# First attention: row gathers issued one at a time, and the late query groups turned from the 23rd maximum on

## The chip, the cores and the metric

One Trainium2 chip, eight cores that run the same program on different rows. Core 2b and core 2b+1 make the two halves of picture b's result. The metric is the device time of the slowest core, in microseconds.

## The reference

Four stages in a row on 4 sequences of 3168 rows of 64 (56 x 56 picture positions and 32 text rows): windowed attention that makes the rows, a global attention, a mixture of experts, a second attention with a strange layout, and a second mixture. The change lies in the global attention ("first attention" here):

```python
def _L0_attn_ref(x, W_qkv, b_qkv, W_proj, b_proj):
    HEADS, HEAD_DIM = 4, 16
    qkv = jnp.einsum('bnc,oc->bno', x, W_qkv) + b_qkv
    q, k, v = ...
    attn = jax.nn.softmax(jnp.einsum('bhnd,bhmd->bhnm', q, k) * SCALE, axis=-1)
    out = jnp.einsum('bhnm,bhmd->bhnd', attn, v)
...
h = h + _L0_attn_ref(_layernorm(h, axis=-1), ...)
```

Each core needs the keys and values of three sequences, but only the queries at the positions that its later stages read.

## The kernel before

The stage is `phase_t`. It is written engine by engine, with semaphores between them.

*Making rows, keys and values.* Three sequences (batches) k = 0, 1, 2 go through 21 steps. Of each step TensorE turns the columns to rows (`forward`), the layer norm is taken, TensorE turns the result back (`back`) and projects keys and values (`keys_values`). The raw and the normalized rows of a batch are stored to DRAM (`h_rows`), the keys in three bf16 parts too (`k_parts`), and SyncE loads the parts back as a stack of 96 lanes (`keys_stack`, into `Ks`). These are large transfers; SyncE's queue holds, in this order, the row stores, key stores and key stacks of the three batches, the values' store (`v_rows`), and the stores and stacks of the queries.

*Gathers.* The rows at which queries are wanted stand in four lists p = 0 to 3 of 5, 5, 13 and 5 tiles (`TILES`) of 128 rows. GpSimd gathers them from `h_rows`, one indirect DMA for each tile: 128 rows of 512 bytes, 64 KB, into `G` (line 675). Each list waits for the row stores of its batch (`rows_gone`), and each DMA adds 16 to the list's semaphore `q_in[p]`. After list 0 GpSimd also stores and stacks the queries of list 0 (`queries_out`, `queries_stack`, lines 603 and 610).

*Queries.* Ten groups g = 0 to 9 of two to four tiles (`QG`) are turned on TensorE (`turn_queries`, line 741, which waits for all the gathers of its list), copied by ScalarE, projected (`queries`, line 748), split in three bf16 parts by ScalarE (lines 1057, 1063) and VectorE (`q_remainder`, line 923, and `q_third_part`, line 930), stored and stacked. Groups 0 and 1 (list 0) are done among the steps of the first part. The eight late groups, `LATE`, are done among the maxima: groups 2 and 3 belong to list 1, groups 4 to 7 to list 2, groups 8 and 9 to list 3.

*Maxima.* For each query tile and each of four heads the score row of 3168 keys is made in seven pieces, six of 454 keys and one of 444 (line 786), into a ring of three PSUM banks, and VectorE takes each piece's maximum (line 976). One such piece is called a maximum here, counted from 0 over tiles, heads and pieces: 28 to a full tile. The first tile's maxima wait for the stacks of list 0's queries and of batch 0's keys. The place of the late groups is counted in maxima:

```python
late_unit = lambda n: 20 + 4 * n
...
if ITEMS[n] == ("unit",) + divmod(late_unit(m), UNITS):
    if m < len(LATE):
        turn_queries(LATE[m])
    if m:
        queries(LATE[m - 1])
```

so late group n is turned just ahead of maximum 20 + 4n and projected ahead of maximum 24 + 4n; VectorE's two steps for it follow at its own maxima 24 + 4n and 28 + 4n. ScalarE has these groups in its queue in the same order ahead of the first exponential.

*Scores.* When the first two tiles have their maxima (some 64 maxima), and all ten query groups are through, the scores begin (line 804), ScalarE takes the exponentials (line 1104), TensorE multiplies by the values (line 816), and the remaining maxima run between them at an even pace.

Of the kernel before, what the change touches and what calls it, by code (L numbers as in the profile page):

```python
# [30 lines left out]
P = 128  # L31
# [448 lines left out]
def phase_t(nc, io, XH, hT, Ks, V, Qs, rows_all, G, consts, eps, later):  # L480
# [6 lines left out]
    with ExitStack() as ctx:  # L487
# [43 lines left out]
        q_in = [sem(f"q_in{p}") for p in range(len(TILES))]  # L531
# [25 lines left out]
        col0 = [sum(TILES[:p]) * P for p in range(len(TILES) + 1)]  # L557

        AT = {0: 2 * per, 1: 2 * per + 1}
        LATE = range(groups_to[0], n_qg)  # L560
        late_unit = lambda n: 20 + 4 * n


        CH_ = []
        for p in range(len(TILES)):
            t = sum(TILES[:p])
# [21 lines left out]
        def rows_gone(eng, k):  # L588
            eng.wait_ge(rows_out[0], 16 * (k + 1))
            eng.wait_ge(rows_out[1], 16 * (k + 1))  # L590
# [10 lines left out]
        def queries_out(eng, p):  # L601
            eng.wait_ge(q2_ready, groups_to[p])
            eng.dma_start(q_parts[:, :, col0[p]:col0[p + 1]].rearrange("a p n -> p a n"), qparts[p]).then_inc(q_out if p else q_out_0, 16)

        def queries_stack(eng, p):
            eng.wait_ge(q_out if p else q_out_0, 16 * max(p, 1))
            cols = slice(col0[p], col0[p + 1])
            src = q_parts[:, :, cols].rearrange("a (h d) n -> a d h n", h=G0)
            for r, pair in enumerate(PARTS):
                eng.dma_start(Qs[r * D0:(r + 1) * D0, :, cols], src[pair[0]]).then_inc(q_stacked[p], 16)  # L610

        with nc.Block() as block:  # L612
# [55 lines left out]
            @block.gpsimd  # L668
            def _(pool):

                for p, src in enumerate((h_rows[0], h_rows[1][0:P * NV], h_rows[1], h_rows[1])):
                    if p < NS:
                        rows_gone(pool, p)
                    for t in range(col0[p] // P, col0[p + 1] // P):
                        pool.indirect_dma_start(G[:, t].rearrange("p a c -> p (a c)"), None, src, bass.IndirectOffsetOnAxis(
                            ap=row_of[:, t:t + 1], axis=0)).then_inc(q_in[p], 16)
                    if p == 0:
                        queries_out(pool, 0)
                        queries_stack(pool, 0)

                pool.wait_ge(bw_done, 2 * per)
                pool.memset(Ks[ROWS:P, ORDER[-1]], 1.0).then_inc(ones_ready, 1)
                pool.wait_ge(ones_ready, 1)

                pool.wait_ge(v_out, 32)
                pool.wait_ge(pv_done, len(WIDTHS[0]) * NT)
                for h in range(G0):
                    pool.indirect_dma_start(Ks[0:ROWS, SLOT[0], h, :], None, k_parts[1], bass.IndirectOffsetOnAxis(
                        ap=k_row_of[:, h:h + 1], axis=0)).then_inc(kv_in, 16)
                pool.indirect_dma_start(V[:, SLOT[0]].rearrange("p t h e -> p (t h e)"), None, v_rows, bass.IndirectOffsetOnAxis(  # L690
                    ap=v_row_of[:, 0:1], axis=0)).then_inc(kv_in, 16)

                pool.wait_ge(o_read, 1)
                for p in range(len(TILES)):
                    pool.memset(O[:, col0[p] + sum(WIDTHS[p]):col0[p + 1]], 1.0)

            @block.tensor
            def _(pe):
# [96 lines left out]
                def scores(c, s, pair):  # L795
                    K, _, col, w = CH_[c]
                    if s == 0 and SLOT[list_of[col // P]] == ORDER[-1]:
                        pe.wait_ge(ones_ready, 1)
                    m = P if s < NT - 1 else LAST
                    g = c * NT + s  # L800
                    if g:
                        pe.wait_ge(p_full, g * 2 + pair - 1)
                    for h in (2 * pair, 2 * pair + 1):
                        last = pe.matmul(pb[0:m, h, 0:w], K[0:M0 + 3, h, s * P:s * P + m], Qs[0:M0 + 3, h, col:col + w],  # L804
                                         start=True, stop=True)
                    last.then_inc(s_full, 1)

                def product(c, s):
                    _, values, col, w = CH_[c]
                    m = P if s < NT - 1 else LAST  # L810
                    pe.wait_ge(p_full, 2 * (c * NT + s) + 2)
                    if s == 0:
                        pe.wait_ge(set_up, 2)
                        wait(pe, o_read, c)
                    for h in range(G0):
                        last = pe.matmul(pb[32 * h:32 * h + D0 + 1, 4, 0:w], values[0:m, s, h, :], prob[0:m, s % 2, h, 0:w],  # L816
                                         start=(s == 0), stop=(s == NT - 1), tile_position=(0, 32 * h))
                    last.then_inc(pv_done, 1)
# [182 lines left out]
            def _(act):  # L1001
# [94 lines left out]
                for c in range(nchunk):  # L1096
                    _, _, col, w = CH_[c]
                    for s in range(NT):
                        m = P if s < NT - 1 else LAST
                        g = c * NT + s  # L1100
                        wait(act, pv_done, g - 1)
                        for pair in range(2):
                            act.wait_ge(s_full, g * 2 + pair + 1)
                            act.activation(prob[0:m, s % 2, 2 * pair:2 * pair + 2, 0:w], pb[0:m, 2 * pair:2 * pair + 2, 0:w],  # L1104
                                           ACT.Exp).then_inc(p_full, 1)
                    act.wait_ge(pv_done, (c + 1) * NT)
                    if c == 0:
                        parts_gone(act)
                    act.activation(O[:, col:col + w], pb[:, 4, 0:w], ACT.Copy).then_inc(o_read, 1)
# [913 lines left out]
def build_program(shapes):  # L2023
# [3 lines left out]
    with ExitStack() as ctx:  # L2027
# [21 lines left out]
        with ExitStack() as attention:  # L2049
            part = lambda n, s, d=F32: attention.enter_context(nc.sbuf_tensor(n, s, d))  # L2050
            Ks = part("Ks", [P, NS, G0, N], BF16)
            V = part("V", [P, NS, NT, G0, D0 + 1])
            consts = {k: part(k, shape) for k, shape in (("wq", [C + 1, C]), ("wk", [P, P]), ("bk", [P, 1]), ("wv", [P, P]), ("bv", [P, C]), ("turn", [P, 4 * C]))}
            consts.update((k, part(k, shape, I32)) for k, shape in (("row_of", [P, QT]), ("k_row_of", [ROWS, G0]), ("v_row_of", [P, 1])))
            consts["ident"] = ident
            phase_a(nc, io, XH, hT, Ks, V, consts)
            Qs = part("Qs", [P, G0, QA], BF16)
            rows = part("rows", [P, 2 * G0 * WIDEST])
            phase_t(nc, io, XH, hT, Ks, V, Qs, rows, rows_G, consts, eps, later)
# [188 lines left out]
```

## Time and profile before

| | us |
|---|---|
| median of 3 runs (lowest, highest) | 1678.96 (1640.80, 1713.27) |
| the profiled execution | 1643.69 |
| its span on the slowest core, core 3 | 1642.1 |
| spans of cores 0 to 3 | 1629.4, 1641.1, 1630.9, 1642.1 |
| spans of cores 4 to 7 | 1613.6, 1614.3, 1617.2, 1618.1 |
| TensorE busy on core 3 | 1455.6 (89%) |
| VectorE, ScalarE, GpSimd busy | 1179.4 (72%), 983.9 (60%), 465.1 (28%) |

A profile is one execution. Times inside it count from the span's start on the core; where nothing else is said, the core is core 3. A wait is the idle time of an engine before an instruction, with the event that ended it.

### The profile page before, as it was taken

What the parts mean: (1) busy time and instruction counts of PE and PEld (TensorE: products, weight loads), DVE (VectorE), ACT (ScalarE), POOL (GpSimd) and SP (SyncE); (2) the same over time, 40 slices, a digit from 0 to 9 for tenths busy, and PEclk for the clock granted to TensorE, in tenths of its full rate; (3) what the DMA queues carried; (4) which work ended last, traced back from release to release, by engine and by line L of the source; (5) the groups of instructions that cost most, each with busy time, mean ns of one, the idle gap of its engine ahead of it and who ended that gap; (6) DMA issues with size and microseconds to landing.
All of it is one profiled execution on the core that took longest, in us unless ns stands there. A gap on an engine that the chain in (4) does not pass through costs nothing. (4 is left out here: it accounts for less than half of the span.)

```text
span 1642.1 us, 32364 instructions; the slowest of 8 cores (1613.6 to 1642.1 us)
## 1 busy us (share of the span) xinstructions
PE 1455.6 (89%) x9653; PEld 863.6 (53%) x9653; DVE 1179.4 (72%) x2224; ACT 983.9 (60%) x1933; POOL 465.1 (28%) x482
## 2 busy tenths in 40 slices
PE   3999978389999999999985999459999999999968
PEld 3777756024434333333324554358888888886412
DVE  4777746388989998887714244349899999999734
ACT  3555556026656657677771233119899999999430
POOL 5777811610010000000003322334444444440202
PEclk9999979559999999999996766759999999999658
DMA  5000017974030000000000000000000000000000
GB/s 74 7 2 3 2 56 133 220 142 86 2 82 2 2 2 1 1 2 1 2 2 16 1 6 7 17 8 1 1 1 1 1 1 1 1 1 1 0 0 11
DMA packets 43244, 36.98 MB, mean 23 GB/s; under 512 B 33969, under 2 KB 38580, under 8 KB 43013
## 3 DMA queue, kind: packets, MB, share of 16 engines
q1 hardware_dynamic: 40150, 28.23, 8.8%
q0 software_dynamic: 2608, 6.67, 1.7%
q8 instruction: 87, 1.43, 0.4%
q14 instruction: 79, 0.65, 0.1%
q10 hardware_dynamic: 320, 0.00, 0.0%
HBM read 21.67 MB, written 13.22 MB: 21 GB/s over the span
## 5 line engine op out<-in xcount | busy, mean ns | idle before, releaser
L976 DVE TENSOR_REDUCE t_mx<-t_ps 128x1 f32<-128x454 f32 (+1 forms) x721 | 416.6, 624 | 85.5 <-PE t_ps L786 67.0
L1104 ACT ACTIVATE rows<-t_ps 128x512 f32<-128x512 f32 (+5 forms) x500 | 328.0, 704 | 150.1 <-PE t_ps L804 143.0
L1642 DVE TENSOR_REDUCE nmx_all<-c_ps 128x1 f32<-128x912 f32 (+3 forms) x416 | 380.3, 975 | 33.0 <-PE c_ps L1561 31.5
L1730 ACT ACTIVATE c_ps<-c_ps,nmx_all 128x912 f32<-128x912 f32 (+3 forms) x416 | 372.4, 900 | 35.2 <-DVE nmx_all L1642 33.2
L1561 PE MATMUL c_ps<-c_stackq,c_stackk 128*128 128x456 f32 (+2 forms) x1456 | 361.9, 388 | 11.7 <-DVE c_stackk L1635 6.3
L1561 PEld LDWEIGHTS c_ps<-c_stackq,c_stackk 128*128 128x128 f32 (+1 forms) x1456 | 255.1, 189 | 84.4 <-issue 62.1
L786 PE MATMUL t_ps<-Ks,Qs 96*128 96x454 bf16 (+1 forms) x700 | 253.7, 379 | 34.7 <-DMA Qs<-q_parts 16.1
L804 PE MATMUL t_ps<-Qs,Ks 99*128 99x256 bf16 (+5 forms) x1000 | 220.5, 303 | 7.2 <-ACT rows L1104 3.3
L816 PE MATMUL t_ps<-rows,V 128*17 128x256 f32 (+5 forms) x2000 | 186.1, 442 | 0.7 <-ACT rows L1104 0.7
L786 PEld LDWEIGHTS t_ps<-Ks,Qs 96*128 96x128 bf16 x700 | 65.0, 98 | 193.7 <-issue 176.3
L804 PEld LDWEIGHTS t_ps<-Qs,Ks 99*128 99x128 bf16 (+1 forms) x1000 | 88.7, 99 | 100.8 <-issue 56.2
L1449 POOL MEMSET f_rh<- 1x3584 f32 x1 | 3.1, 3076 | 398.1 <-POOLq L612 398.1
L1540 PE MATMUL c_ps<-xqkv,XH 65*128 65x152 f32 (+2 forms) x528 | 88.2, 310 | 10.1 <-ACT c_yq L1703 8.3
L1540 PEld LDWEIGHTS c_ps<-xqkv,XH 65*128 65x128 f32 x528 | 84.3, 209 | 14.4 <-issue 11.3
L1730 ACT ACTIVATION_READ_ACCUMULATOR c_ps<-c_ps,nmx_all 128x1 f32 (+1 forms) x416 | 88.0, 212 | 0.0
L323 POOL TENSOR_TENSOR a_kexp<-a_kv,a_mask 128x896 f32<-128x896 f32 x42 | 71.7, 1708 | 40.2 <-DVE a_kv L269 39.8
L196 PE MATMUL a_p_vw<-a_w,a_vexp 128*128 128x128 f32 x588 | 78.5, 287 | 4.0 <-POOL a_vexp L323 2.7
L196 PEld LDWEIGHTS a_p_vw<-a_w,a_vexp 128*128 128x128 f32 x588 | 71.4, 198 | 13.7 <-issue 13.7
L323 POOL TENSOR_TENSOR a_vexp<-a_kv,a_mask 128x896 f32<-128x896 f32 x42 | 71.8, 1710 | 8.8 <-POOL a_kexp L323 7.9
L816 PEld LDWEIGHTS t_ps<-rows,V 128*17 128x17 f32 (+1 forms) x2000 | 35.1, 95 | 69.1 <-issue 68.6
L1666 POOL CAST c_stackq<-c_yq 128x456 fp32r<-128x456 f32 (+1 forms) x49 | 27.6, 563 | 140.4 <-ACT c_yq L1703 140.4
L363 ACT ACTIVATE a_mixed<-a_p_mix 128x256 f32<-128x256 f32 x42 | 16.1, 384 | 73.0 <-PE a_p_mix L216 73.0
(255 smaller groups left out, 1789.2 us busy)
## 6 DMA issues: line engine op xcount, KB each, us to landing
Ks<-k_parts SPq DMA_DIRECT2D x18, 396.0 KB, 13.3
k_parts<-XH SPq DMA_DIRECT2D x12, 288.0 KB
h_rows<-rows SPq DMA_DIRECT2D x2, 896.0 KB, 8.8
v_rows<-V SPq DMA_DIRECT2D x2, 850.0 KB, 19.9
h_rows<-rows SPq DMA_DIRECT2D x2, 768.0 KB
Qs<-q_parts SPq DMA_DIRECT2D x6, 208.0 KB, 7.1
XH<-in_x SPq DMA_DIRECT2D x3, 378.0 KB, 6.2
XH<-in_x SPq DMA_DIRECT2D x3, 351.0 KB, 10.5
```

What stands on the lines that cost most here:

```text
L196: last = pe.matmul(p_vw[:, w // 4, w % 4 * P:(w % 4 + 1) * P], vexp[:, g % 2, w, :, :].rearrange("p h k -> p (h k)"), w2[:].rearrange("p t ...
L323: pool.tensor_tensor(dst[:, g % 2], kv[:, g % 2, which, :].rearrange("p (w k) -> p w k", k=WT).unsqueeze(2).to_broadcast([P, HW, NH, WT]), ...
L786: pe.matmul(pb[:, bank, 0:k1 - k0], Qs[0:ROWS, h, t * P:(t + 1) * P], K[0:ROWS, h, k0:k1], start=True, stop=True).then_inc(mu_full, 1)
L804: last = pe.matmul(pb[0:m, h, 0:w], K[0:M0 + 3, h, s * P:s * P + m], Qs[0:M0 + 3, h, col:col + w], start=True, stop=True)
L816: last = pe.matmul(pb[32 * h:32 * h + D0 + 1, 4, 0:w], values[0:m, s, h, :], prob[0:m, s % 2, h, 0:w], start=(s == 0), stop=(s == NT - 1), ...
L976: dve.tensor_reduce(mx[:, t % 2, h, k:k + 1], pb[:, 5 + n % RING, 0:min(KU, N - k * KU)], AX.X, ALU.max, negate=True).then_inc(mu_free, 1)
L1104: act.activation(prob[0:m, s % 2, 2 * pair:2 * pair + 2, 0:w], pb[0:m, 2 * pair:2 * pair + 2, 0:w], ACT.Exp).then_inc(p_full, 1)
L1540: last = pe.matmul(pb[:, bank, part * w:(part + 1) * w], wh[:, G, part, :], xqkv[:, col:col + w], start=True, stop=True)
L1561: last = pe.matmul(pb[0:w, 2 * u + half, 0:3 * n_q], stackk[:, buf, t * P:t * P + w], rows[:, :, at:at + n_q], start=(q == 0), stop=(q == 1))
L1642: dve.tensor_reduce(nmx_all[0:w, G, n:n + 1], block_of(w, n % UT), AX.XY if len(places(n % UT)) == 2 else AX.X, ALU.max, negate=True).then ...
L1666: pool.tensor_copy(stack.rearrange("p (j n) -> p j n", j=3)[:, :, at:at + w], part_of(whole, G, at, w)).then_inc(higher_ready, 1)
L1730: act.activation(scores, scores, ACT.Exp, bias=nmx_all[0:w, G, n:n + 1], accum_out=es_all[0:w, G, n:n + 1]).then_inc(exp_done, 1)
```

## The change

Two edits in `phase_t`. GpSimd now waits, after every row gather that it issues, until that gather has landed, before it goes on in its queue. And the place of the eight late query groups is moved by three maxima, on TensorE and on VectorE.

```diff
         LATE = range(groups_to[0], n_qg)
-        late_unit = lambda n: 20 + 4 * n
+        late_unit = lambda n: 23 + 4 * n
...
                     for t in range(col0[p] // P, col0[p + 1] // P):
                         pool.indirect_dma_start(G[:, t].rearrange("p a c -> p (a c)"), None, src, bass.IndirectOffsetOnAxis(
                             ap=row_of[:, t:t + 1], axis=0)).then_inc(q_in[p], 16)
+                        pool.wait_ge(q_in[p], 16 * (t - col0[p] // P + 1))
```

The lines below the second edit are numbered one higher after the change.

On GpSimd, from the first gather of list 0 to the rows of ones (`Ks`), before:

```order
L675 DMA G<-h_rows0,row_of 128x128 [waits t_s_rows_out0,t_s_rows_out1]
L675 DMA G<-h_rows0,row_of 128x128 x4
L603 DMA q_parts<-XH 64x3x640 [waits t_s_q2_ready]
L610 DMA Qs<-q_parts 16x4x640 [waits t_s_q_out_0]
L610 DMA Qs<-q_parts 16x4x640 x5
L675 DMA G<-h_rows1,row_of 128x128 [waits t_s_rows_out0,t_s_rows_out1]
L675 DMA G<-h_rows1,row_of 128x128 x4
L675 DMA G<-h_rows1,row_of 128x128 [waits t_s_rows_out0,t_s_rows_out1]
L675 DMA G<-h_rows1,row_of 128x128 x17
L682 MEMSET Ks 32x12672 [waits t_s_bw_done]
```

and the same place now:

```order
L675 DMA G<-h_rows0,row_of 128x128 [waits t_s_rows_out0,t_s_rows_out1]
L675 DMA G<-h_rows0,row_of 128x128 [waits t_s_q_in0] x4
L603 DMA q_parts<-XH 64x3x640 [waits t_s_q_in0,t_s_q2_ready]
L610 DMA Qs<-q_parts 16x4x640 [waits t_s_q_out_0]
L610 DMA Qs<-q_parts 16x4x640 x5
L675 DMA G<-h_rows1,row_of 128x128 [waits t_s_rows_out0,t_s_rows_out1]
L675 DMA G<-h_rows1,row_of 128x128 [waits t_s_q_in1] x4
L675 DMA G<-h_rows1,row_of 128x128 [waits t_s_q_in1,t_s_rows_out0,t_s_rows_out1]
L675 DMA G<-h_rows1,row_of 128x128 [waits t_s_q_in2] x13
L675 DMA G<-h_rows1,row_of 128x128 [waits t_s_q_in3] x4
L683 MEMSET Ks 32x12672 [waits t_s_q_in3,t_s_bw_done]
```

Nothing is moved on GpSimd: the 28 gathers stand where they stood, and each instruction behind one has a wait for it.

On TensorE, among the maxima (`t_ps<-Ks,Qs`), from maximum 14 to the turn of the first group of list 2 (`t_ps<-ident,G` with the wait for `q_in2`), with the projections (`t_ps<-t_xTq,wq`), before:

```order
L786 MATMUL t_ps<-Ks,Qs 128x454 [waits t_s_mu_free] x6
L741 MATMUL t_ps<-ident,G 64x128 [waits t_s_xq_ready,t_s_q_in1]
L741 MATMUL t_ps<-ident,G 64x128 x2
L786 MATMUL t_ps<-Ks,Qs 128x444 [waits t_s_mu_free]
L786 MATMUL t_ps<-Ks,Qs 128x454 [waits t_s_mu_free] x3
L741 MATMUL t_ps<-ident,G 64x128 [waits t_s_xq_ready,t_s_q_in1]
L741 MATMUL t_ps<-ident,G 64x128
L748 MATMUL t_ps<-t_xTq,wq 64x384 [waits t_s_xq_ready,t_s_qrest_ready]
L786 MATMUL t_ps<-Ks,Qs 128x454 [waits t_s_mu_free] x3
L786 MATMUL t_ps<-Ks,Qs 128x444 [waits t_s_mu_free]
L741 MATMUL t_ps<-ident,G 64x128 [waits t_s_xq_ready,t_s_q_in2]
```

and the same stretch now:

```order
L787 MATMUL t_ps<-Ks,Qs 128x454 [waits t_s_mu_free] x6
L787 MATMUL t_ps<-Ks,Qs 128x444 [waits t_s_mu_free]
L787 MATMUL t_ps<-Ks,Qs 128x454 [waits t_s_mu_free] x2
L742 MATMUL t_ps<-ident,G 64x128 [waits t_s_xq_ready,t_s_q_in1]
L742 MATMUL t_ps<-ident,G 64x128 x2
L787 MATMUL t_ps<-Ks,Qs 128x454 [waits t_s_mu_free] x4
L742 MATMUL t_ps<-ident,G 64x128 [waits t_s_xq_ready,t_s_q_in1]
L742 MATMUL t_ps<-ident,G 64x128
L749 MATMUL t_ps<-t_xTq,wq 64x384 [waits t_s_xq_ready,t_s_qrest_ready]
L787 MATMUL t_ps<-Ks,Qs 128x444 [waits t_s_mu_free]
L787 MATMUL t_ps<-Ks,Qs 128x454 [waits t_s_mu_free] x3
L742 MATMUL t_ps<-ident,G 64x128 [waits t_s_xq_ready,t_s_q_in2]
```

The first late turn stands ahead of maximum 23 in place of 20, and the one that waits for list 2 ahead of maximum 31 in place of 28; nothing else has moved there.

## Rows read from the trace of the kernel before

**Rows 1.** Busy us (x instructions) of each engine by stage, TensorE's clock, DMA share, GB/s.
```profile
333.00:372.00 39.00, 31.93 (x76) 8.72 (x76) 32.01 (x65) 10.00 (x21) 3.02 (x1) 0.50 0.78 142
372.00:867.00 495.00, 481.61 (x3825) 179.09 (x3822) 401.96 (x816) 332.68 (x511) 6.39 (x10) 0.99 0.06 15
```
**Rows 2.** Timeline of TensorE: start us, us, instruction, count [idle before, what ended it].
```profile
264.52 0.49 PE L741 MATMUL t_ps<-ident,G 128*64 128x128 f32 x3
...
302.87 10.54 PE L786 MATMUL t_ps<-Ks,Qs 96*128 96x454 bf16 x20 [16.11 <-DMA Qs<-q_parts]
313.20 0.85 PE L741 MATMUL t_ps<-ident,G 128*64 128x128 f32 x3
313.84 1.33 PE L786 MATMUL t_ps<-Ks,Qs 96*128 96x444 bf16 x3
324.38 0.54 PE L786 MATMUL t_ps<-Ks,Qs 96*128 96x454 bf16 x1 [9.21 <-DVE t_mx L976]
...
331.82 1.06 PE L741 MATMUL t_ps<-ident,G 128*64 128x128 f32 x4
...
333.86 1.98 PE L786 MATMUL t_ps<-Ks,Qs 96*128 96x454 bf16 x4
...
371.06 0.59 PE L804 MATMUL t_ps<-Qs,Ks 99*128 99x256 bf16 x2 [1.10 <-DVE Qs L986]
```
**Rows 3.** Timeline of ScalarE and VectorE, the three waits of this stretch.
```profile
253.22 0.38 ACT L1029 ACTIVATE t_xT<-t_ps 128x256 f32<-128x256 f32 x1 [3.80 <-remote]
...
320.04 0.48 ACT L1049 ACTIVATE t_xTq<-t_ps 64x384 f32<-64x384 f32 x1 [32.67 <-remote]
...
323.62 0.62 DVE L976 TENSOR_REDUCE t_mx<-t_ps 128x1 f32<-128x444 f32 x1 [9.28 <-remote]
```
**Rows 4.** Timeline of GpSimd, first and last of each burst of gathers.
```profile
245.63 1.08 POOL L675 DMA_INDIRECT G<-h_rows,row_of  x1 [34.27 <-DMA h_rows<-rows]
...
250.67 0.94 POOL L675 DMA_INDIRECT G<-h_rows,row_of  x1 [0.27 <-issue]
...
287.92 3.09 POOL L610 DMA_DIRECT2D Qs<-q_parts  x6 [8.61 <-DMA q_parts<-XH]
291.28 1.01 POOL L675 DMA_INDIRECT G<-h_rows,row_of  x1 [0.27 <-issue]
...
296.25 0.95 POOL L675 DMA_INDIRECT G<-h_rows,row_of  x1 [0.27 <-issue]
303.77 0.94 POOL L675 DMA_INDIRECT G<-h_rows,row_of  x1 [6.57 <-DMA h_rows<-rows]
...
324.40 0.94 POOL L675 DMA_INDIRECT G<-h_rows,row_of  x1 [0.27 <-issue]
```
**Rows 5.** Core 4: first and 13th gather of list 2, and TensorE's wait for them.
```profile
303.78 0.94 POOL L675 DMA_INDIRECT G<-h_rows,row_of  x1 [9.26 <-DMA h_rows<-rows]
...
318.75 0.94 POOL L675 DMA_INDIRECT G<-h_rows,row_of  x1 [0.30 <-issue]
...
325.65 1.03 PE L741 MATMUL t_ps<-ident,G 128*64 128x128 f32 x4 [10.05 <-DMA G<-h_rows,row_of]
```
**Rows 6.** Timeline in the second attention: gathers (GpSimd) and their first readers (TensorE).
```profile
1061.52 0.94 POOL L1659 DMA_INDIRECT c_xg<-x_tm,XH  x1 [0.27 <-issue]
...
1064.03 1.03 PE L1584 MATMUL c_ps<-ident,c_xg 128*64 128x128 f32 x4 [1.33 <-DMA c_xg<-x_tm,XH]
...
1066.38 0.94 POOL L1659 DMA_INDIRECT c_xg<-x_tm,XH  x1 [0.27 <-issue]
...
1068.97 1.03 PE L1584 MATMUL c_ps<-ident,c_xg 128*64 128x128 f32 x4 [3.91 <-DMA c_xg<-x_tm,XH]
```
**Rows 7.** Busy us in stretches of 5 us; the DMA share is the last but one.
```profile
290.00:295.00 5.00, 0.00 (x0) 0.00 (x0) 0.00 (x0) 0.00 (x0) 3.95 (x6) 0.50 1.07 312
...
345.00:350.00 5.00, 4.74 (x12) 1.31 (x10) 4.06 (x7) 1.80 (x4) 0.00 (x0) 0.50 0.95 332
...
355.00:360.00 5.00, 4.02 (x9) 0.96 (x8) 4.36 (x8) 1.83 (x4) 0.00 (x0) 0.50 0.10 21
```

## The prediction

> **What bounds the kernel now.** I read the table of busy time by stage first, because the change lies in one short stage. The reader should see there that from 372 us on TensorE works 481.61 of 495 us, so the attention proper is bound by TensorE and takes over any lateness with which it begins; from 333 to 372 us it works 31.93 of 39 us at half clock [rows 1]. Second the timeline of TensorE from the first maximum to the first scores. Twenty maxima run from 302.87 without a gap, the first late turn stands at 313.20, and then TensorE is idle 9.21 us before the maximum at 324.38; the third late turn comes at 331.82 and the scores at 371.06 [rows 2]. Third, who was late in that gap: VectorE waited 9.28 us and ScalarE too, both for an event that the profile ties to no instruction ("remote"), though TensorE had begun the work they wait for at 313.20 to 313.84; the same shows once at 253.22, for 3.80 us [rows 2, 3]. Fourth the timeline of GpSimd. The gathers leave in three bursts, five from 245.63, five from 291.28, and 13 and five in one row from 303.77 to 324.40, 1.21 us apart and 0.94 us long [rows 4]. Both gaps lie where gathers are in flight. So TensorE loses some 10 us there on this core (18.6 us from the first to the third late turn, for eight maxima at 0.5 us and two groups of queries at 2 us), and on core 4 a plain wait of 10.05 us for the gathers [rows 5].
>
> **The change, part by part.** It adds 28 waits to GpSimd's queue and moves eight turns, with their projections and the two VectorE steps that follow each, three maxima later. It adds no work for TensorE, VectorE or ScalarE.
>
> *The price of one gather.* Before, a gather costs 1.21 us of GpSimd's time. After, it costs its issue, its flight, and the step to the next issue. Where the DMA engines are otherwise free, the second attention shows it: a gather issued at 1061.52 is read at 1064.03, one issued at 1066.38 at 1068.97, so 2.5 to 2.6 us [rows 6]; with the 0.27 us between issues, 2.8 us. Where the DMA engines are full no row shows a lone gather. From below the bound is that same 2.8 us; the nearest row of a gather is the 13th of list 2 on core 4, issued at 318.75 and read at 325.65, 6.9 us [rows 5]; from above, the query stack on GpSimd's own queue, whose six issues ended at 291.01 and which TensorE had at 302.87, 11.9 us later, 12.8 with an issue [rows 2, 4]. I take 8 us, near the row of a gather.
>
> The Trainium skill ("DMA: Bandwidth & Descriptors", "Anatomy of one DMA") gives a DMA about 2.0 us fixed plus its bytes at 436 GB/s, and its "Rules for kernel authors" say to issue early and wait late, so that the fixed part overlaps. By it 64 KB take an estimated 2.15 us, 0.35 us less than the row, and the sum would come out 4 us lower; the rows decide.
>
> *List 0 (five gathers).* From 245.63 at 2.8 us each, the last lands about 259.6; the transposes that need them stood at 264.52 [rows 2]. Behind the last wait on GpSimd's queue stands the query store, which waits for later work anyway. Cost nothing; without that cover of 5 us, as much as the gathers overrun. The 3.80 us at 253.22 may go with the burst: between 0 and 3.8 us gained, I take 2.
>
> *Lists 1 and 2 (18 gathers).* They start at 291.28 as before, for what precedes them is unchanged. The DMA engines are full then (share 1.07), still 0.95 at 345 to 350 us, and free from 355 (0.10) [rows 7]. The 18 gathers no longer sit in the middle of that traffic, so I let it end at 345. From 291 to 345 us, 54 us at 8 us: seven gathers, namely list 1 (by about 331) and two of list 2. Eleven are left, at 2.8 us: 31 us, so list 2 has landed at 376.
>
> *TensorE.* Maxima 0 to 22 end at about 315 as the pace before says. The first late turn, now before maximum 23, waits for list 1: to about 331, where before maximum 23 came at 324.38. Eight maxima later, before maximum 31, stands the turn of list 2's first group, and it waits for all 13 gathers of that list: to 376. Behind that wait are queued all maxima from 31 on, and behind them VectorE's maxima, ScalarE's exponentials and the stores of the queries. Turn and projection take 2.04 us (331.82 to 333.86), so maximum 31 starts at 378. Before, it is the last of the four from 333.86 on in 1.98 us, at 335.3 [rows 2]. That is 43 us later. The gaps of before are inside this difference, so nothing more is to be gained for them.
>
> *List 3.* Its five gathers land 14 us later, at 390. Its turn stands 16 maxima on: four times 2.04 + 1.98 us, at 394. No wait of its own. Behind its last gather GpSimd has only the rows of ones for list 2's scores and the gathers of list 3's keys, both wanted long after. From there on everything follows as before: the same count of maxima up to the scores, which begin near 412, and TensorE-bound work that cannot catch up.
>
> *Sum.* 1643.69 + 43 - 2 = about 1685 us. The base is the profiled execution's own time; it lies 35 us below the median of the three runs shown (1678.96) and near the lowest (1640.80). A run that is as far off would carry its own offset on top.
>
> **The rivals.**
>
> *Full traffic costs little (not slower).* If a lone gather lands in 2.8 us even under the stacks, 18 take 50 us: list 2 is there at 342, maximum 31 at 344, 8 us later, and less up to 3.8 us for the vanished gap at 253: some 1647 us, and 1643 if each takes 2.6. The gaps "remote" go, and a wait of like length takes their place. For it: the gather carries 64 KB only, and pipelined, 13 of them took 21.9 us on core 4 (303.78 to 325.65) [rows 5]. Against it: the query stack on the same queue took 11.9 us [rows 2, 4]. It decides, for staying within 2%, where the mean price under traffic is under 5.5 us: then ten gathers fit before 345, and the delay is under 33 us. The Trainium skill ("DMA: Bandwidth & Descriptors", "Queues, rings and completion order") speaks for it: a DMA engine takes turns between the queues that have work, a packet at a time, so that a lone gather would wait for one packet of the other queue. By that rule this rival's time holds; the row of the query stack does not fit it well.
>
> *In between.* 4 to 5.5 us a gather, or traffic that ends before 340: ten to thirteen gathers by then, 15 to 33 us later, about 1668 us.
>
> *Worse.* 12 us a gather: four or five by 345, thirteen or fourteen left, 38 us, or 45 if the quiet price is 3.3 us: list 2 at 383 to 390, maximum 31 50 to 56 us later, 1694 to 1700 us. For it the query stack's 11.9 us; against it, the stores between the two key stacks are short.
>
> *Faster.* TensorE's completions come late wherever gathers fly in bursts, and the change ends the bursts. But the 13 gathers cannot all land before 336 at any price the rows show (18 x 2.5 us from 291.28), and maximum 31 was at 335.3. So this stage cannot give more than a few us.
>
> **How the numbers follow.** The likeliest: 5.5 to 11 us a gather, 33 to 48 us, 1677 to 1692 us, chance 0.52; worse 0.12; in between 0.20; traffic costs little 0.13; faster 0.03. Two per cent, about what a measurement of this kernel can tell from no change, are 33 us. Slower by over 2%: 0.52 + 0.12 = 0.64. Within: 0.20 + 0.13 = 0.33. Faster: 0.03. The range that leaves out the lower part of the cheap case and the upper part of the worse one, with room for the offset of a run, is 1652 to 1710 us.
>
> **What would show it.** In the profile after: gathers on GpSimd apart by 2.6 to 3 us while the DMA engines are idle and by over 6 us between 300 and 345; a wait of TensorE for the gathers at the late turn before maximum 31, ended between 365 and 385; scores beginning near 412; the stage from there on of unchanged length; no "remote" gap of several us between 303 and 330. Wrong would be: gathers under 4 us apart throughout, list 2 landed before 350, or scores that begin where they did. If the scores start 40 us late and the end does not move, the view of a TensorE-bound stage is wrong.

## The result, and the profile after

The changed kernel takes 1717.39 us (median of 4 runs, 1714.78 to 1718.90), the kernel before 1661.28 on the same chip (median of 4 runs, two of them near 1642). The ratio is 1.041 [1.035, 1.048], with slowed runs left out. So the change makes the kernel slower, by some 70 us, where 41 were predicted. The profiled execution took 1718.72 us, its span is 1717.2 us on core 3.

Timeline of TensorE, core 3, changed kernel: start, duration, instruction, count, and the idle time before it with what ended it.

```profile
287.82 0.82 PE L742 MATMUL t_ps<-ident,G 128*64 128x128 f32 x3 [23.78 <-DMA G<-h_rows,row_of]
...
324.67 12.15 PE L787 MATMUL t_ps<-Ks,Qs 96*128 96x454 bf16 x23 [12.64 <-DMA Qs<-q_parts]
368.30 0.82 PE L742 MATMUL t_ps<-ident,G 128*64 128x128 f32 x3 [31.47 <-DMA G<-h_rows,row_of]
...
411.29 1.03 PE L742 MATMUL t_ps<-ident,G 128*64 128x128 f32 x4 [36.58 <-DMA G<-h_rows,row_of]
...
413.30 1.97 PE L787 MATMUL t_ps<-Ks,Qs 96*128 96x454 bf16 x4
...
448.46 0.58 PE L805 MATMUL t_ps<-Qs,Ks 99*128 99x256 bf16 x2 [1.10 <-DVE Qs L987]
```

Three turns now wait for gathers: list 0's for 23.78 us, where that of before had no wait at 264.52; list 1's for 31.47; list 2's for 36.58. The scores begin at 448.46 instead of 371.06 [rows 2]. All three waits hang on GpSimd, whose timeline shows when each gather left and how long GpSimd had waited for the one ahead:

```profile
257.17 0.95 POOL L675 DMA_INDIRECT G<-h_rows,row_of  x1 [2.31 <-DMA G<-h_rows,row_of]
262.48 0.94 POOL L675 DMA_INDIRECT G<-h_rows,row_of  x1 [4.37 <-DMA G<-h_rows,row_of]
277.29 0.94 POOL L675 DMA_INDIRECT G<-h_rows,row_of  x1 [13.87 <-DMA G<-h_rows,row_of]
...
311.60 1.18 POOL L675 DMA_INDIRECT G<-h_rows,row_of  x1 [0.27 <-issue]
327.10 0.98 POOL L675 DMA_INDIRECT G<-h_rows,row_of  x1 [14.31 <-DMA G<-h_rows,row_of]
338.59 0.94 POOL L675 DMA_INDIRECT G<-h_rows,row_of  x1 [10.51 <-DMA G<-h_rows,row_of]
341.79 0.94 POOL L675 DMA_INDIRECT G<-h_rows,row_of  x1 [2.25 <-DMA G<-h_rows,row_of]
358.36 0.94 POOL L675 DMA_INDIRECT G<-h_rows,row_of  x1 [15.63 <-DMA G<-h_rows,row_of]
369.02 0.94 POOL L675 DMA_INDIRECT G<-h_rows,row_of  x1 [9.72 <-DMA G<-h_rows,row_of]
372.34 0.94 POOL L675 DMA_INDIRECT G<-h_rows,row_of  x1 [2.38 <-DMA G<-h_rows,row_of]
...
408.30 0.94 POOL L675 DMA_INDIRECT G<-h_rows,row_of  x1 [2.36 <-DMA G<-h_rows,row_of]
```

Most waits are of two kinds, about 2.3 us and some 10 to 16; one of 4.37 stands between them, ahead of the gather at 262.48. Beside them, the issues of the three key stacks on SyncE's queue, and the stretches behind them (busy time by engine, then clock, DMA share, GB/s):

```profile
261.99 2.91 SPq L639 DMA_DIRECT2D Ks<-k_parts  x6
...
309.28 3.71 SPq L639 DMA_DIRECT2D Ks<-k_parts  x6
...
340.67 2.73 SPq L639 DMA_DIRECT2D Ks<-k_parts  x6
```

```profile
264.00:285.00 21.00, 0.04 (x1) 0.00 (x0) 1.21 (x4) 0.47 (x2) 0.94 (x1) 0.60 1.03 123
313.00:335.00 22.00, 10.17 (x20) 2.05 (x20) 10.17 (x20) 0.00 (x0) 0.98 (x1) 0.50 1.02 147
342.00:363.00 21.00, 0.00 (x0) 0.00 (x0) 0.00 (x0) 0.00 (x0) 1.67 (x2) 0.50 1.03 121
372.00:411.00 39.00, 2.59 (x6) 0.39 (x4) 3.21 (x8) 1.01 (x2) 11.32 (x12) 0.50 0.08 20
...
448.00:942.00 494.00, 482.38 (x3796) 178.57 (x3797) 401.79 (x815) 331.65 (x508) 5.11 (x9) 0.98 0.07 16
```

The reader should put these side by side: behind the issue of each key stack the DMA engines are full (share 1.02 or 1.03) for 21 or 22 us, and the long waits stand with these stretches, two to a stack (the second of list 0 is that of its last gather, from 278.23 to the turn at 287.82). From 372 us on the share is 0.08, and twelve gathers follow each other at (408.30 - 372.34) / 11 = 3.27 us. In the last row TensorE works 482.38 of 494 us, as it did before (481.61 of 495 [rows 1]), and from there to the end both kernels need 775 us: the whole loss lies ahead of the scores. Between 240 and 450 us no wait of several us is put down to "remote" any more; the kernel before had those of [rows 3].

### The profile page after: what moved, and what is told of

Same layout as the page of the kernel before. It is cut to its first block and busy times, and to the rows that moved or that the text cites. A ratio compares the mean times of both kernels' runs of the same rounds, so it can differ in the third digit from the quotient of the medians.

```text
span 1717.2 us, 32392 instructions; the slowest of 8 cores (1688.1 to 1717.2 us)
## 1 busy us (share of the span) xinstructions
PE 1453.2 (85%) x9653; PEld 860.7 (50%) x9653; DVE 1179.4 (69%) x2224; ACT 985.4 (57%) x1933; POOL 465.1 (27%) x482
## 5 line engine op out<-in xcount | busy, mean ns | idle before, releaser
L1562 PEld LDWEIGHTS c_ps<-c_stackq,c_stackk 128*128 128x128 f32 (+1 forms) x1456 | 255.1, 189 | 84.7 <-issue 62.2
L1541 PEld LDWEIGHTS c_ps<-xqkv,XH 65*128 65x128 f32 x528 | 84.3, 209 | 14.6 <-issue 11.4
L742 PE MATMUL t_ps<-ident,G 128*64 128x128 f32 x28 | 7.7, 408 | 91.8 <-DMA G<-h_rows,row_of 91.8
L1050 ACT ACTIVATE t_xTq<-t_ps 64x384 f32<-64x384 f32 (+2 forms) x10 | 4.6, 463 | 121.5 <-PE t_ps L742 121.4
## 6 DMA issues: line engine op xcount, KB each, us to landing
XH<-in_x SPq DMA_DIRECT2D x3, 351.0 KB, 14.1
```

What stands on the lines that cost most here:

```text
L1541: last = pe.matmul(pb[:, bank, part * w:(part + 1) * w], wh[:, G, part, :], xqkv[:, col:col + w], start=True, stop=True)
L1562: last = pe.matmul(pb[0:w, 2 * u + half, 0:3 * n_q], stackk[:, buf, t * P:t * P + w], rows[:, :, at:at + n_q], start=(q == 0), stop=(q == 1))
```

## The experiments

For each kernel, on core 3: the start of the first maximum and of the scores, counted from the issue of the first gather (so that what earlier stages vary drops out), and the time's ratio to the kernel before on the same chip. The runs were spread over several chips; on cores 4 to 7 the kernel before has its scores at 119.8 to 123.8 us, so differences of a few us between rows say little.

| kernel | first maximum | scores | ratio |
|---|---|---|---|
| before | 57.2 | 125.4 | |
| changed kernel | 74.2 | 198.0 | 1.041 [1.035, 1.048] |
| e1 shift only | 57.9 | 126.5 | 1.002 [0.998, 1.006] |
| e2 waits only | 77.1 | 198.3 | 1.046 [1.039, 1.053] |
| e3 waits in list 0 | 77.2 | 143.2 | 1.014 [1.007, 1.020] |
| e4 waits in lists 1 to 3 | 56.5 | 181.2 | 1.037 [1.028, 1.045] |
| e5 wait after every 2nd | 66.7 | 168.4 | 1.024 [1.020, 1.028] |
| e5 wait after every 4th | 52.5 | 141.9 | 1.011 [1.006, 1.016] |
| e6 turns wait for their tiles | 73.3 | 191.6 | 1.037 [1.034, 1.041] |
| e7 each stack after its list | 58.9 | 192.5 | 1.037 [1.034, 1.040] |
| e10 stacks 1, 2 after all lists | 65.2 | 159.8 | 1.025 [1.014, 1.036] |
| e11 no stack beside a gather | 58.4 | 152.9 | 1.023 [1.019, 1.027] |
| e8 bursts, stack 1 late | 56.6 | 125.5 | 0.996 [0.990, 1.002] |
| e9 every 4th, stack 1 late | 56.0 | 129.3 | 0.999 [0.997, 1.002] |
| e12 every 5th, stacks last | 54.0 | 113.0 | 0.991 [0.987, 0.995] |

**Which part of the change costs.** e1 leaves the waits out, e2 keeps the old `late_unit`, e3 and e4 make the wait depend on the list:

```diff
-        late_unit = lambda n: 23 + 4 * n     # e2 alone
+        late_unit = lambda n: 20 + 4 * n
...
-                        pool.wait_ge(q_in[p], 16 * (t - col0[p] // P + 1))     # e1 alone
...
+                        if p == 0:     # e3; e4: p > 0
-                        pool.wait_ge(q_in[p], 16 * (t - col0[p] // P + 1))
+                            pool.wait_ge(q_in[p], 16 * (t - col0[p] // P + 1))
```

> Theory A (the wait behind each gather, at its price under traffic, is the whole loss): without the waits the gathers go out in bursts as before and the later unit number costs or gives less than 5 us: 1640 to 1649 us beside a kernel before of about 1644, scores beginning within 4 us of 371. Theory B (the later turns carry part of the loss, as the last turn now stands closer to the end of the maxima): at least 8 us longer, 1652 or more, with the wait ahead of the scores on TensorE.

> Theory A: as the changed kernel within 5 us (1712 to 1722), since TensorE waits for list 1 and list 2 at whichever unit the turn stands. Theory B (the later unit costs something of its own): at least 8 us shorter than the changed kernel. Theory C (the later unit saves something, by letting maxima go ahead of a turn that waits): at least 8 us longer, 1725 or more.

> Theory A: the fourth and fifth gather of list 0 fall behind the first key stack, the first turn waits 20 to 25 us, the first maximum comes 17 to 22 us later, and all behind it is carried along: 1661 to 1667 us beside a kernel before of about 1644. Theory D (the lists do not add: with lists 1 to 3 going out in a burst, the late start of the maxima is caught up before the scores): less than 8 us longer, under 1652.

> Theory A: the first maximum stands where it stood before (about 303), lists 1 and 2 meet the second and third key stack as in the changed kernel, scores begin 50 to 58 us later: 1694 to 1702 us. Theory D (the lists do not add: list 0's loss only moved the start of a train that the later gathers bound anyway): within 6 us of the changed kernel, 1711 or more. Theory E (list 0's loss is larger than its 20 us, because it pushes lists 1 and 2 under heavier traffic): 1685 or less.

Theory A held in all four (e2 within 0.5% of the changed kernel, e4 3 us above its time): the later turn is worth nothing either way. Measured from the first gather, the scores are 17.8 us later with list 0's waits, 55.8 with the others', together 73.6, where the whole change has 72.5. So the lists add, and it is the waits behind the gathers that cost. The turn of list 0 in e3 shows the first part on its own:

```profile
284.60 0.82 PE L743 MATMUL t_ps<-ident,G 128*64 128x128 f32 x3 [23.39 <-DMA G<-h_rows,row_of]
```

**Does a second gather in flight cost extra?** The wait stands behind every D-th gather, D = 2 and 4:

```diff
+                        if (t - col0[p] // P + 1) % D == 0:
-                        pool.wait_ge(q_in[p], 16 * (t - col0[p] // P + 1))
+                            pool.wait_ge(q_in[p], 16 * (t - col0[p] // P + 1))
```

> The wait stands behind every second gather of a list. Theory A (the price is a delay that gathers in flight together share): a pair costs about what one gather costs in the changed kernel, 4.2 us in quiet and 11 to 16 under traffic; lists 1 and 2 land some 50 us earlier than in the changed kernel, the first turn waits under 12 us, scores begin at 385 to 405: 1655 to 1680. Theory F (the price is each gather's share of the engines' rate, so a pair costs twice a single one): within 10 us of the changed kernel, 1707 or more.

> The wait stands behind every fourth gather of a list. Theory A: list 0 keeps its time (four land before the key stack starts, the fifth goes at once), list 1 pays one price and list 2 three: the turn before maximum 31 waits 0 to 25 us, 1640 to 1668; the long waits for nothing that the profile shows (9 us on TensorE and on VectorE in the kernel before) become shorter or go. Theory F: 1690 or more.

GpSimd's timeline of the first of these, core 3, in list 1 and list 2:

```profile
305.63 0.99 POOL L675 DMA_INDIRECT G<-h_rows,row_of  x1 [0.27 <-issue]
322.51 0.94 POOL L675 DMA_INDIRECT G<-h_rows,row_of  x1 [15.89 <-DMA G<-h_rows,row_of]
...
332.81 0.94 POOL L675 DMA_INDIRECT G<-h_rows,row_of  x1 [8.14 <-DMA G<-h_rows,row_of]
...
371.51 0.94 POOL L675 DMA_INDIRECT G<-h_rows,row_of  x1 [2.38 <-DMA G<-h_rows,row_of]
```

A pair waits as long as a single gather did, 8 to 16 us beside a stack and 2.4 alone. The price is a delay, not a share of the engines' rate: theory F falls. The time of pairs, 1685.41 us, is above its forecast (1655 to 1680), since list 0 still met the stack (its turn waited 12.67 us) and lists 1 and 2 two stacks. Fours fell inside (1663.08), though the turn before maximum 31 waited 29.25 us on core 3, over the 25 allowed; on core 7, its slowest, all waits for "remote" in this stage are 0.8 us together.

**Is the last landing the bound?** e6 lets a turn wait for its own tiles only:

```diff
-                    pe.wait_ge(q_in[p], 16 * TILES[p])
+                    pe.wait_ge(q_in[p], 16 * (t1 - col0[p] // P))
```

> The changed kernel, with TensorE waiting only for the gathers of the tiles that a group turns, not for the whole list. Theory H (the landing of the very last gather, near 429, bounds the scores as soon as the other waits are shorter): scores begin 5 to 12 us earlier, at 436 to 443, and the kernel takes 1705 to 1713. Theory G (waiting for whole lists is itself a main part of the loss): scores 25 us or more earlier, 1692 or less.

Scores 6.3 us earlier, 1709.17 us: theory H. Waiting for whole lists is a small part.

**Moving the key stacks.** e7 puts on SyncE, ahead of `keys_stack(k)`, a wait for list k, for k = 0, 1, 2: `sp.wait_ge(q_in[k], 16 * TILES[k])`. e10 and e11 have single waits as the changed kernel, and this queue:

```diff
+                sp.wait_ge(q_in[0], 16 * TILES[0])    # e11 alone
                 keys_stack(0)
...
+                sp.wait_ge(q_in[3], 16 * TILES[3])    # e10, e11, e12; e8, e9: list 2
                 keys_stack(1)
                 keys_out(2)
+                queries_out(sp, 1)
+                queries_stack(sp, 1)
                 keys_stack(2)
...
-                for p in (1, 2, 3):
+                for p in (2, 3):
```

> The changed kernel, with each key stack issued only once the gathers of its list have landed. Theory A (the high price is time behind the key stack's packets): list 0 lands near 267 and the first turn waits under 5 us, gathers of lists 1 and 2 take 3.3 to 5 us each, the turn before maximum 31 waits until about 355, scores begin at 385 to 400: 1657 to 1675. Theory I (the price comes from whatever else the cores move, or from the gather itself): gathers of list 1 still take 10 us or more, 1700 or more.

> The changed kernel, with the first key stack held until list 0 has landed, the second and third until list 3 has (and the query stack of list 1 issued ahead of the third key stack), so that no gather of the four lists meets a key stack. Theory A (a gather alone costs 3.3 us, and a key stack costs its own length on whichever list it meets): list 1 lands near 314, list 2 near 356, the turn before maximum 31 waits until then, no wait for list 3, scores begin at 388 to 398: 1658 to 1672. Theory L (loss under load comes from the other transfers too): lists land 15 us or more later, 1685 or more.

> The run e10 with its first key stack held as well, until list 0 has landed. Theory A (28 gathers at 3.3 us each are what is left, and the stack met by list 0 costs what it delays the first maximum, 8 us in e10): the first turn waits under 5 us, list 2 lands 118 us after the first gather, scores begin 150 to 156 us after the first gather (125 in the kernel before, 160 in e10): 1676 to 1690 us, the later key stacks giving some 8 us of it away behind the start of the scores. Theory L (other transfers carry a part): scores 162 us or more after the first gather, 1694 or more.

In e7 the time missed, 1708.49 us, but not by theory I. GpSimd's timeline there (core 5, the slowest):

```profile
266.26 0.94 POOL L678 DMA_INDIRECT G<-h_rows,row_of  x1 [4.20 <-DMA G<-h_rows,row_of]
270.45 0.94 POOL L678 DMA_INDIRECT G<-h_rows,row_of  x1 [3.25 <-DMA G<-h_rows,row_of]
...
319.28 0.94 POOL L678 DMA_INDIRECT G<-h_rows,row_of  x1 [2.35 <-DMA G<-h_rows,row_of]
...
342.12 0.94 POOL L678 DMA_INDIRECT G<-h_rows,row_of  x1 [13.31 <-DMA G<-h_rows,row_of]
352.31 0.94 POOL L678 DMA_INDIRECT G<-h_rows,row_of  x1 [9.25 <-DMA G<-h_rows,row_of]
...
404.10 0.94 POOL L678 DMA_INDIRECT G<-h_rows,row_of  x1 [13.81 <-DMA G<-h_rows,row_of]
414.86 0.94 POOL L678 DMA_INDIRECT G<-h_rows,row_of  x1 [9.82 <-DMA G<-h_rows,row_of]
```

List 0 is free of its stack (its turn waited 7.31 us on core 3, over the 5 of the forecast), and the first maximum is back at 58.9 us. List 1 has most of its gathers at 2.4 us a wait. But a stack released by the end of one list runs beside the next: list 2 and list 3 each lose two waits of 13 and 9 to 10 us. My forecast had left that out. In these runs the price goes with the stack, whichever gathers it meets.

e10 was built without the wait ahead of the first key stack that its expectation names, so list 0 still met that stack (first turn 23.10 us late), and its time of 1692.25 us lies above the forecast; e11 has it. There the timeline of TensorE shows what is left with no key stack near the gathers:

```profile
304.79 12.15 PE L791 MATMUL t_ps<-Ks,Qs 96*128 96x454 bf16 x23 [15.83 <-DMA Qs<-q_parts]
319.04 0.82 PE L746 MATMUL t_ps<-ident,G 128*64 128x128 f32 x3 [2.11 <-DMA G<-h_rows,row_of]
...
362.10 1.03 PE L746 MATMUL t_ps<-ident,G 128*64 128x128 f32 x4 [36.64 <-DMA G<-h_rows,row_of]
...
399.29 0.59 PE L809 MATMUL t_ps<-Qs,Ks 99*128 99x256 bf16 x2 [1.10 <-DVE Qs L991]
```

Its GpSimd shows one long wait even so, the first of list 1:

```profile
295.88 1.01 POOL L679 DMA_INDIRECT G<-h_rows,row_of  x1 [0.27 <-issue]
305.72 0.99 POOL L679 DMA_INDIRECT G<-h_rows,row_of  x1 [8.83 <-DMA G<-h_rows,row_of]
309.02 0.94 POOL L679 DMA_INDIRECT G<-h_rows,row_of  x1 [2.31 <-DMA G<-h_rows,row_of]
```

No key stack is near it. The row store of batch 2 was issued at 292.21 and the query stack of list 0 from 292.52 on, and the share of the DMA engines from 295 to 300 us is 1.08. So a large transfer other than a key stack seems to make a gather wait too; no run moves these two.

Scores 152.9 us after the first gather, list 2 at 115.7, 1682.16 us, all as theory A had it (the first turn waited 5.14 us, a little over the 5). So of the 72.5 us by which the changed kernel begins its scores later, 27.5 remain with no key stack near (some 6.5 of them the long wait just shown, 8.83 - 2.3), and the other 45 come with the three stacks. What stands behind the stacks in SyncE's queue was held back with them, and no run moves it alone; but in e7 the long waits begin with a stack's issue each time. The first alone has no fixed share: 6.9 us between e10 and e11, 17.8 in e3. The lateness of list 0 pushes its query stack too: in e3 that was issued at 307.07, the second key stack at 308.14, and the first maximum had to wait until 324.89 (in the changed kernel 308.24, 309.28 and 324.67); in e10, with no key stack there, from 302.86 to 310.70.

**What the bursts cost, and a version that uses it.** e8 has no waits behind gathers, e9 one behind every fourth, both with the queue of e10, but the second stack held until list 2 has landed.

> No waits behind the gathers; the second key stack held until list 2 has landed (and the query stack of list 1 issued ahead of the third). Theory J (long waits for a semaphore from another engine need no more than a burst of gathers): between 300 and 335 TensorE or VectorE still waits 7 to 10 us for nothing that the profile shows, scores begin at 365 to 375: 1638 to 1652. Theory K (they need the burst and a key stack at once): no such wait over 4 us, scores at 350 to 360: 1624 to 1636.

> As the run before it, with the wait behind every fourth gather. Theory A: four gathers cost about 6.2 us in quiet, list 1 lands near 305 and list 2 near 328, TensorE waits for neither, the maxima run unbroken, scores begin at 350 to 360: 1624 to 1640, at or below the kernel before. Theory M (what is won there is given back where the later second key stack is waited for, near the 73rd maximum): scores early, but the kernel 1642 or more.

e8 on core 3: VectorE's wait in the timeline, and the stretch around it (columns as above).

```profile
330.14 0.63 DVE L979 TENSOR_REDUCE t_mx<-t_ps 128x1 f32<-128x454 f32 x1 [10.68 <-remote]
```

```profile
320.00:325.00 5.00, 0.15 (x1) 0.00 (x0) 0.00 (x0) 0.00 (x0) 3.78 (x4) 0.50 0.24 52
```

The wait began at 319.46, with the DMA engines at a share of 0.24; the second key stack was issued at 325.65, when six of the 10.68 us had passed: theory J on this core. On cores 4 to 7 the same burst gave no such wait (core 7's first scores came 109.6 us after its first gather). Nor has the kernel before one of 2.5 us or more there, with the stack in its old place, so these cores cannot tell J from K, and why the two halves of the chip differ stays open. In e9, on core 3, GpSimd's last gather of list 3 was issued at 351.07 after a wait of 15.62 us, because the second stack, released by list 2, met list 3. TensorE waited 8.36 us for list 2 and 9.25 for list 3; neither theory had that, and the scores were no earlier.

So e12 takes the queue of e10, and

```diff
-        late_unit = lambda n: 23 + 4 * n
+        late_unit = lambda n: 27 + 4 * n
...
+                        if (t - col0[p] // P + 1) % 5 == 0:
-                        pool.wait_ge(q_in[p], 16 * (t - col0[p] // P + 1))
+                            pool.wait_ge(q_in[p], 16 * (t - col0[p] // P + 1))
```

> The wait behind every fifth gather, late turns from the 27th maximum on, the second and third key stack held until list 3 has landed. Theory A: list 2 lands near 328 and list 3 near 340, no gather meets a stack and no engine waits over 3 us for nothing that the profile shows, maxima run unbroken from 303, scores begin 108 to 116 us after the first gather (125 in the kernel before): 1628 to 1638. Theory M (the later key stacks give it back behind the start of the scores): scores early, but 1641 or more.

1633.86 us, ratio 0.991 [0.987, 0.995]: 0.9% below the kernel before, a small gain that the interval keeps clear of 1. Its slowest core (core 1), TensorE and GpSimd:

```profile
306.36 13.22 PE L791 MATMUL t_ps<-Ks,Qs 96*128 96x454 bf16 x25 [16.11 <-DMA Qs<-q_parts]
...
330.27 1.03 PE L746 MATMUL t_ps<-ident,G 128*64 128x128 f32 x4 [3.22 <-DMA G<-h_rows,row_of]
```

```profile
316.83 0.94 POOL L678 DMA_INDIRECT G<-h_rows,row_of  x1 [2.42 <-DMA G<-h_rows,row_of]
...
324.92 0.94 POOL L678 DMA_INDIRECT G<-h_rows,row_of  x1 [2.29 <-DMA G<-h_rows,row_of]
```

Five gathers cost 8.09 us, and TensorE's only wait for them is 3.22 us. VectorE has one of 3.98 us behind it, put down to no instruction, where the forecast allowed 3. On core 3 the scores begin 113.0 us after the first gather, 12.5 sooner than before. Batch size, place of the stacks and place of the turns were not separated in it.

## Why the prediction was too low

The direction, the place and the carrying over were as predicted: waits of TensorE for whole lists at the turns, no own wait for list 3, scores later, the TensorE-bound stage behind them unchanged. The range missed, and three terms of the sum are at fault.

- **List 0, "Cost nothing", was the step that failed.** The text gave the condition, a cover of 5 us, and then took the quiet price for all five gathers. The fourth was issued at 262.48, when the key stack of batch 0, issued at 261.99, was on its way. Two gathers met it, the turn waited 23.78 us, and the first maximum came 16.9 us later than before, counted from the first gather. e3 has that alone: 17.8 us at the scores. "They start at 291.28 as before" fell with it: list 1 left at 311.60. The stack had also moved. It left 11.5 us after the first gather, in the kernel before 16.1 (261.73, shown below, and 245.63 [rows 4]). On cores 0 to 3 it leaves after 14.2 to 16.1 us in the kernels that send list 0 as one burst (before, e1, e4, e8, e12), and after 11.4 to 12.1 in those with a wait behind each of its gathers and the stack not held (the changed kernel, e2, e3, e10). So the 3.80 us at 253.22, of which the sum took 2 as a gain, may be what brought the stack onto list 0; that link is argued, not shown. In e11 the fifth gather was issued 15.2 us after the first, so by estimate a stack at 16.1 would have met that one alone.
- **The price under traffic, 8 us, was too small for a gather beside a key stack.** The waits are 13.87, about 9.6, 14.31, 10.51, 15.63 and 9.72 us, in the mean 12.3, and with 0.94 of issue 13.2, over the upper bound of 12.8. The row of the query stack (11.9 us), which I set aside for the nearer row of a gather, was the better one: it was a lone transfer beside others, the row store of 286.91 and the second key stack of 294.24 (below), while the gather on core 4 was the last of a train. The rival of 1647 us leaned on the Trainium skill's rule that a DMA engine takes turns between queues a packet at a time ("DMA: Bandwidth & Descriptors", "Queues, rings and completion order"). Its reading, that a lone gather waits for one packet, does not agree with the 9 to 16 us that lone gathers beside a stack waited.
- **The quiet price, 2.8 us, measured 3.27.** The rows of the second attention gave issue to read; the step from a landing to the next issue was taken as 0.27 us. Eleven gathers at 0.47 us are 5 us.

SyncE's queue in the kernel before, core 3:

```profile
261.73 2.81 SPq L639 DMA_DIRECT2D Ks<-k_parts  x6
...
286.91 2.78 SPq L621 DMA_DIRECT2D h_rows<-rows  x2
294.24 2.68 SPq L639 DMA_DIRECT2D Ks<-k_parts  x6
```

From the first maximum to the scores the changed kernel needs 123.8 us, before 68.2 [rows 2]: 55.6 more, against the 43 of the sum; e4 has 55.8. The two price terms account for the difference: from the first gather of list 1 to the turn of list 2 the train took 99.7 us (311.60 to 411.29), where the sum had 84.7 (291.28 to 376). "Worse" had 50 to 56 us for these lists, and with list 0's 16.9 us it would have been near the result: it was the right price in the wrong number of lists. The gain of 2 us from the vanished "remote" wait does not show in the time, and the shift, taken as costing nothing, costs nothing (e1).

## What to carry to other kernels

A wait behind each transfer of a train multiplies its latency by their number, and latency beside a large transfer is no multiple of its own bytes: look at what the other queues issue in the same microseconds, for every list and not only for the one that is late already, and price a lone small transfer by how long a large one holds the engines. Cover of a few us ahead of such a transfer was none here, and a change can bring the transfer forward. Where a train is too dense, wait behind every few of it and move the large transfer out of its way, then check what that transfer meets next.

## What was not expected of the hardware

- A 64 KB gather issued beside a key stack lands after 9 to 16 us where one alone takes 2.3, two of them fill the stack's 21 us, and a second gather in flight rides along at no cost (e5: 15.89 us for a pair).
- A burst of unwaited gathers holds up signals between other engines: 10.68 us on VectorE in e8, six of them with the DMA engines a quarter busy and no key stack under way, and none of 2.5 us or more ahead of the scores where every gather has a wait behind it. The experiments show it with the bursts and not without; what inside the chip delays the signal they do not show.
- Only half of the chip is touched, and not always the same half. In e9 (fours) the first key stack left 14.1 to 16.1 us after the first gather on cores 0 to 3 and 11.5 to 11.6 on cores 4 to 7; in e5 (fours), on another chip, it left after 14.2 to 15.5 us on cores 4 to 7 and 11.5 to 11.6 on cores 0 to 3. Why is open.
